# Row tiles ahead of a pair's scores, shifts and values ahead of the choice of experts, and the output bias as a TensorE product, in a fused cross-attention and mixture-of-experts kernel

## The chip, the cores and the metric

One Trainium2 chip, one of its NeuronCores. The metric is the device time of one execution in microseconds, the median of several runs.

## The reference

The input x has 2 batches of 1024 tokens with 256 features. The first half is a gated cross-attention with 16 heads of 16 features over 154 keys of a context:

```python
x = x + tanh(g_xattn) * attention(layernorm(x), ctx, ctx, mask, Wq, bq, Wk, bk, Wv, bv, Wo, bo)
x = x + tanh(g_ffn) * moe(layernorm(x), Wg, W1, b1, W2, b2)
```

`attention` is the usual one: projections with bias, scores over 4, masked keys at -1e9, softmax, values, and `@ Wo.T + bo`. `moe` takes the two best of 8 experts for each token (logits `x @ Wg`), gives each expert at most 538 token rows in order of the tokens, computes `gelu(rows @ W1 + b1) @ W2 + b2` with a hidden size of 1024, and adds the two results with their gate weights. The order of the rows within an expert comes from a running count over all tokens, so a chunk of tokens can be placed only when the counts of the chunks before it are there.

## The kernel before, in words

Each engine has its own program, written out by hand; semaphores tie them together, and the order of the code is the order of the engine. TensorE (PE), VectorE (DVE), ScalarE (ACT), GpSimd (POOL) and SyncE (SP, DMA issue only) each run the same two nested loops: over 4 chunks c of 512 tokens (`NCH`, four row tiles of 128 tokens each), and over 8 pairs j of heads (`PAIRS`). After the loops comes the rest of the last chunk (the tail), and then a loop over the 8 experts.

What one pair (c, j) holds:

- PE `scores(c, j)` (L1143): six products of 512 columns into three PSUM banks; ACT `exps` (L599) takes their exponentials to `p`; DVE `lows` (L745 is the line of its instruction) makes the low bf16 halves `pl`; PE `values(c, j)` (L1155) multiplies both with the values, one pair later; ACT `pv_out` (L606) copies the result to `ou`.
- In pairs 3 to 6 of chunks 0 to 2, the maxima of the next chunk are made beside it. PE `score_rows(c + 1, ...)` (L1119, instructions on L1100 and L1101) computes eight row tiles per pair, for two heads each, into two PSUM banks in turn; DVE `maxes` (L789) reduces each. A bank is free for the next row tile when its maximum has been read. The row tiles read the queries `qs` of the next chunk, which come over a bounce through DRAM (`s_qin`).
- In pair 7 the maxima become the shifts of the exponents: DVE `m_halves` (L803, L804), PE `shift_rows` (L1131), ACT `m_rows`, and a DMA that spreads the row over the pairs.

Beside chunk c runs the rest of chunk c-1, function `post(c - 1, j)` of each engine: `attend` (L817 to L822) at j = 0, the transposes at 1, the output product with `wo` at 2 (PE L1084), then DVE `residual` (L833, `x2 = x + tanh(g) * product`) and the second layernorm, the transposes of its result at 4, the logits at 5, DVE `choose` (L852 to L862) at 6, and at 7 the positions: PE first issues eight filling matmuls (`keep_clock`, L1116, results not used), waits for `msum` of `choose`, and makes the counts (L1203 to L1207); DVE `gate_sum` and `place` (L877 to L885) turn them into row addresses. POOL sends each row tile to its experts with two indirect DMAs per tile (`dispatch`, L485). Chunk 2 is placed in the tail, not at its pair 7. `norm_x(c + 2)` (L750 to L760) of DVE ends chunks 0 and 1; its reciprocal root is made by POOL (L435), whose queue holds two DMAs of `dispatch` ahead of it in chunk 1.

On DVE the order within pair 6 is maxes, lows, choose, and in pair 7 m_halves, lows, gate_sum, place. On PE it is in pair 7 scores(7), shift_rows, filling matmuls and counts, values(6), values(7).

The bias `bo` is spread over 128 partitions (`boB`), scaled by tanh(g) on DVE (L947), and added to all of x by POOL, 4 instructions of 128x256 per chunk (`add_bias`, L443); `residual` waits for them (`s_xb`).

Of the kernel before, what the change touches and what calls it, by code (L numbers as in the profile page):

```python
# [8 lines left out]
BF16 = mybir.dt.bfloat16  # L9
I32 = mybir.dt.int32  # L10
U32 = mybir.dt.uint32
ALU = mybir.AluOpType
# [90 lines left out]
def build(nc, a):  # L103
    ctx = ExitStack()
    with ctx:  # L105
        def sb(name, shape, dt):
            return ctx.enter_context(nc.sbuf_tensor(name, shape, dt))
# [26 lines left out]
        bvB = sb("bvB", [P, D], F32)  # L134
        boB = sb("boB", [P, D], F32)
        wgf = sb("wgf", [P, KD, E], F32)
        wq = sb("wq", [P, KD, D], F32)
# [76 lines left out]
        s_v = sem("s_v")  # L214
        s_ve, s_rstd, s_xn, s_xb = sem("s_ve"), sem("s_rstd"), sem("s_xn"), sem("s_xb")
        s_xt = sem("s_xt")
# [212 lines left out]
        def _(pool):  # L429
# [6 lines left out]

            def add_bias(c):

                pool.wait_ge(s_xn, QT * (c + 1))
                if c == 0:  # L440
                    pool.wait_ge(s_bo, 1)
                for i in range(QT):
                    pool.tensor_tensor(x[:, c * QT + i, :], x[:, c * QT + i, :], boB[:], ALU.add).then_inc(s_xb, 1)  # L443

            def ids(c):
# [4 lines left out]
                pool.tensor_copy(v, tokid[:, c * QT:(c + 1) * QT].unsqueeze(2)).then_inc(s_ids, 1)  # L450

            steps = [0]

            def then(ins):

                steps[0] += 1
                ins.then_inc(s_pool, 1)
                pool.wait_ge(s_pool, steps[0])

# [30 lines left out]
            rsqrt(0, ve, rstd, s_ve, s_rstd)  # L490
            pool.memset(mp[:].rearrange("p a b -> p (a b)").bitcast(U32), 0).then_inc(s_zero, 1)
            pool.dma_start(boB[:], bcast(a["bo"], P)).then_inc(s_side, 16)
            pool.dma_start(trif[:], a["before"]).then_inc(s_side, 16)
# [10 lines left out]
            ids(1)  # L504
            add_bias(0)
            add_bias(1)
            for c in range(NCH):
# [17 lines left out]
                if 1 <= c < NCH - 1:  # L525
                    dispatch(c - 1, range(1, QT))
                    ids(c + 1)
                if c + 2 < NCH:
                    add_bias(c + 2)
            rsqrt(NCH - 1, ve2, rstd2, s_ve2, s_rstd2)  # L530
# [24 lines left out]
        def _(act):  # L555
# [91 lines left out]
            for c in range(NCH):  # L647
                for j in range(PAIRS):
# [5 lines left out]
                    if c + 1 < NCH:  # L654
                        if j == 0:
                            turn("xt", xt, s_xt, c + 1, [(s_ql, 2 * (c + 1))])
                        if j == 1:
                            q_high(c + 1)
                    if c >= 1 and not (c == NCH - 1 and j == 7):
                        post(c - 1, j)  # L660
                    if j == 7 and c + 1 < NCH:
                        m_rows(c + 1)
                    if j >= 1:
                        pv_out(c, j - 1)
                pv_out(c, PAIRS - 1)
            for j in range(PAIRS):
# [61 lines left out]
        def _(dve):  # L728
# [96 lines left out]
            def residual(c):  # L825
                for g in range(2):
                    wait_full(dve, ("wo", c, g))
                    if g == 0:
                        dve.wait_ge(s_xb, QT * (c + 1))
                        if c >= 1:  # L830
                            dve.wait_ge(s_x2out, 16 * c)
# [114 lines left out]
            dve.wait_ge(s_tanh, 1)  # L946
            dve.tensor_scalar(boB[:], boB[:], tgx, None, ALU.mult).then_inc(s_bo, 1)  # L947
            mark(dve.tensor_copy(trib[:], trif[:]))
            mark(dve.memset(onesb[:], 1.0))
            for c in range(NCH):  # L950
                for j in range(PAIRS):
                    if c + 1 < NCH:
                        if j == 1:
                            q_low(c + 1)
                        if 3 <= j <= 6:
                            maxes(c + 1, (2 * j - 6, 2 * j - 5))
                    if j == 7 and c + 1 < NCH:
                        m_halves(c + 1)
# [106 lines left out]
        def _(pe):  # L1065
# [14 lines left out]

            def product(out, lhs, rhs):

                for k in range(KD):
                    mm = pe.matmul(out, lhs(k), rhs(k), start=(k == 0), stop=(k == KD - 1))  # L1084
                return mm
# [86 lines left out]
            def post(c, j):  # L1172
# [4 lines left out]
                if j == 2:  # L1177
                    pe.wait_ge(s_att, KD * (c + 1))
                    if c == 0:
                        pe.wait_ge(s_wo, 16)  # L1180
                    for g in range(2):
                        o = begin(("wo", c, g))
                        for u in range(2):
                            q = slice((2 * g + u) * P, (2 * g + u + 1) * P)
                            mm = product(o[:, u * D:(u + 1) * D], lambda k: att[:, k, q], lambda k: wo[:, k, :])
                        finish(("wo", c, g), mm)
# [62 lines left out]
            for c in range(NCH):  # L1249
                for j in range(PAIRS):  # L1250
                    if j == 0:
                        pe.wait_ge(s_m0, c + 1)
                    if j == 1:
                        pe.wait_ge(s_mrep, 16 * (c + 1))
                    scores(c, j)
                    if c + 1 < NCH:
# [5 lines left out]
                        if j == 1:  # L1262
                            queries(c + 1)
                        if j == 3:
                            pe.wait_ge(s_qin, 48 * (c + 2))
                        if 3 <= j <= 6:
                            for g in range(2 * QT):
                                score_rows(c + 1, (2 * j - 6 + g // QT,), (g % QT,))
                                if g % 2:
                                    values(c, j - 1, (g // 2,))  # L1270
                        if j == 7:
                            shift_rows(c + 1)
                    if c >= 1 and not (c == NCH - 1 and j == 7):
                        post(c - 1, j)
# [10 lines left out]
                    if j >= 1 and not (c + 1 < NCH and 3 <= j <= 6):  # L1285
                        values(c, j - 1)
                values(c, PAIRS - 1)
            keep_clock(10)
# [141 lines left out]
```

## Time and profile before

| | us |
|---|---|
| median of 3 runs | 522.87 |
| the three runs | 522.87, 519.06, 522.98 |
| the profiled execution | 520.16 |
| its span, first to last instruction | 518.3 |
| mean granted TensorE clock | 0.927 of full speed |

Busy time over the span: PE 424.7 us (82%), DVE 327.8 (63%), POOL 164.3 (32%), ACT 157.5 (30%). In a row of the trace the first number is the start in us from the beginning of the span and the second the time to the end of the group; what stands in brackets at the end is the idle time of the engine just before it and what released it. A row of the windows view has the stretch, its length, then the busy us (and instructions) of PE, PEld (weight loads), DVE, ACT and POOL, or of the one engine asked for, the granted clock, the DMA share and GB/s. Two levels of the clock occur: 1.00 in a row is 2.4 GHz, 0.50 is 1.2 GHz.

### The profile page before, as it was taken

The numbers are of one execution on the slowest core, as the hardware profiler recorded it, in microseconds if no ns is written. First come the engines' busy times: TensorE is split into PE (matmuls) and PEld (weight loads), VectorE is DVE, ScalarE is ACT, GpSimd is POOL, SyncE is SP. The second block draws the span as 40 slices with busy tenths as digits, with TensorE's granted clock in tenths as the row PEclk, the third lists the DMA queues.
The fourth block names the chain that finished last, engine by engine and source line by source line (L and its number), as shares of the span: only waits on it lengthen the run. The fifth ranks groups of instructions, "written<-read, shape, count | busy, mean of one in ns | idle before, by whom it ended". The sixth has DMA issues, their size and how long they took to land. (4 is left out here: it accounts for less than half of the span.)

```text
span 518.3 us, 8948 instructions
## 1 busy us (share of the span) xinstructions
PE 424.7 (82%) x3475; PEld 323.1 (62%) x3484; DVE 327.8 (63%) x762; ACT 157.5 (30%) x343; POOL 164.3 (32%) x150
## 2 busy tenths in 40 slices
PE   2797798779869796887704799999999999999890
PEld 2343455456546463665502698888889898989790
DVE  2667788977877767767470484757576656667320
ACT  2203434433334232563000523233232414141400
POOL 5204300410076002700472025161607070527042
PEclk9989979998999887998856999999999999999995
DMA  8492516061724100210223207163636454433021
GB/s 239 103 226 99 146 43 250 19 187 50 286 61 143 41 1 19 84 42 1 72 85 94 86 9 202 41 175 75 167 84 133 117 125 123 93 113 36 9 27 17
DMA packets 45616, 50.85 MB, mean 98 GB/s; under 512 B 10532, under 2 KB 42026, under 8 KB 45348
## 3 DMA queue, kind: packets, MB, share of 16 engines
q1 hardware_dynamic: 25784, 28.76, 18.4%
q0 software_dynamic: 14480, 15.30, 13.8%
q10 hardware_dynamic: 5316, 6.30, 3.7%
q8 instruction: 24, 0.39, 0.3%
q14 instruction: 12, 0.10, 0.1%
HBM read 36.20 MB, written 18.20 MB: 105 GB/s over the span
## 5 line engine op out<-in xcount | busy, mean ns | idle before, releaser
L1354 PE MATMUL ps<-w,p 128*108 128x256 bf16 (+1 forms) x320 | 88.9, 278 | 0.0
L703 ACT ACTIVATE x<-ps,b1c 128x270 f32<-128x270 f32 x112 | 48.1, 482 | 128.8 <-PE ps L1332 128.8
L1352 PE MATMUL ps<-w,x 128*108 128x256 bf16 (+1 forms) x280 | 78.0, 278 | 2.2 <-DVE p L745 2.0
L1353 PE MATMUL ps<-qs,x 128*108 128x256 bf16 (+1 forms) x280 | 76.5, 273 | 0.0
L745 DVE TENSOR_TENSOR p<-x 128x538 bf16<-128x538 f32 x56 | 40.3, 720 | 47.1 <-ACT x L703 47.0
L1332 PE MATMUL ps<-ks,w 128*128 128x270 bf16 x256 | 66.7, 280 | 2.7 <-DVE ks L745 1.9
L1333 PE MATMUL ps<-ks,w 128*128 128x268 bf16 x256 | 65.8, 281 | 0.0
L548 POOL DMA_INDIRECT out_y<-ou,idt x20 | 40.6, 2029 | 79.1 <-DVE ou L1039 60.3
L548 POOL DMA_INDIRECT out_y<-xs,idt x20 | 40.5, 2023 | 72.2 <-DVE xs L1039 65.5
L745 DVE TENSOR_TENSOR pl<-p 103x1536 bf16<-103x1536 f32 x32 | 56.4, 1767 | 9.2 <-ACT p L603 9.2
L789 DVE TENSOR_REDUCE nm<-ps 128x2 f32<-128x308 f32 x96 | 42.8, 475 | 15.3 <-PE ps L1101 11.3
L603 ACT ACTIVATE p<-ps 103x512 f32<-103x512 f32 x96 | 50.6, 601 | 4.1 <-PE ps L1152 2.9
L1100 PE MATMUL ps<-mq,idb 128*128 128x308 bf16 x128 | 40.9, 326 | 11.2 <-DMA qs<-q_high 5.8
L745 DVE TENSOR_TENSOR qs<-w 128x256 bf16<-128x256 f32 x128 | 45.2, 415 | 0.0
L1354 PEld LDWEIGHTS ps<-w,p 128*108 128x108 bf16 (+1 forms) x320 | 40.8, 127 | 0.0
L1101 PE MATMUL ps<-ks,qs 96*128 96x308 bf16 x128 | 40.6, 324 | 0.0
L1116 PE MATMUL ps<-qhl,idb 128*128 128x512 bf16 x83 | 25.9, 466 | 16.1 <-DMA expert_rows<-xs,dsti 15.2
L1151 PE MATMUL ps<-mt,idb 103*103 103x512 bf16 x96 | 38.5, 401 | 0.3 <-ACT qs L577 0.3
L1167 PE MATMUL ps<-vs,p 103*128 103x66 bf16 x384 | 34.6, 199 | 5.1 <-DVE pl L745 3.9
L1352 PEld LDWEIGHTS ps<-w,x 128*108 128x108 bf16 (+1 forms) x280 | 36.3, 130 | 3.9 <-DVE p L745 3.3
L485 POOL DMA_INDIRECT expert_rows<-xs,dsti x32 | 34.3, 1072 | 13.4 <-issue 10.0
L1152 PE MATMUL ps<-qs,ks 128*103 128x512 bf16 x96 | 38.0, 395 | 0.0
(141 smaller groups left out, 770.5 us busy)
## 6 DMA issues: line engine op xcount, KB each, us to landing
w<-in_W SPq DMA_DIRECT2D x12, 1024.0 KB, 7.0
expert_rows<-in_empty POOLq DMA_DIRECT2D x8, 546.4 KB, 5.2
w<-in_W ACTq DMA_DIRECT2D x4, 1024.0 KB, 7.9
xgbuf<-expert_rows SPq DMA_DIRECT2D x7, 438.8 KB
x<-in_x SPq DMA_DIRECT2D x4, 512.0 KB, 5.7
qs<-q_high SPq DMA_DIRECT2D x8, 256.0 KB, 3.8
out_y<-x SPq DMA_DIRECT2D x4, 512.0 KB, 3.4
qs<-q_low SPq DMA_DIRECT2D x4, 256.0 KB, 4.4
```

The source lines that it names most:

```text
L548: pool.indirect_dma_start(out=a["out"], out_offset=bass.IndirectOffsetOnAxis(ap=idt[0:n, e % 2, t:t + 1].bitcast(U32), axis=0), in_=yb[e % ...
L603: act.activation(p32[0:ROWS, n % 2, t, :], ps[0:ROWS, SC[t], :], ACT.Exp, scale=float(DK) ** -0.5).then_inc(sc_free[t], 1)
L703: act.activation(hrow(m)[:, w], ps[:, H_BANK[b], 0:(CA if ch == 0 else CB)], ACT.Gelu_apprx_tanh, bias=b1c[:, par, m:m + 1]).then_inc(h_fr ...
L745: return dve.tensor_tensor(eng_out, full_, hi(full_), ALU.subtract)
L789: dve.tensor_reduce(nm[:, i, 2 * j:2 * j + 2], ps[:, MX[n % 2], 0:2 * KEYS].rearrange("p (h k) -> p h k", h=2), AX.X, ALU.max, negate=True ...
L1100: pe.matmul(o, idb[:], mq[:, qt, 0:2 * KEYS], start=True, stop=False)
L1101: return pe.matmul(o, qs[0:96, c % 2, j, i * P:(i + 1) * P], ks[0:96, b, j, 0:2 * KEYS], start=False, stop=True)
L1332: ma = pe.matmul(ps[:, H_BANK[b0], 0:CA], l, r[:, 0:CA], start=(n == 0), stop=(n == 5))
L1333: mb = pe.matmul(ps[:, H_BANK[b1], 0:CB], l, r[:, CA:CAP], start=(n == 0), stop=(n == 5))
L1352: pe.matmul(o, hh, wh, start=(m == 0), stop=False)
L1353: pe.matmul(o, hh, wl, start=False, stop=False)
L1354: mm = pe.matmul(o, hlo, wh, start=False, stop=(m == HM - 1))
```

## The change

Six edits, in the code of four engines:

1. In pairs 4, 5 and 6 of chunks 0 to 2, PE issues the first two of the eight row tiles ahead of `scores(c, j)`.
2. At pair 3 of these chunks, PE issues eight filling matmuls between `scores(c, 3)` and its wait for `s_qin`.
3. DVE's `m_halves` moves from the start of pair 7 to pair 6, behind the maxes and ahead of `lows` and `choose`.
4. At pair 7, `values(c, 6)` stands ahead of `post(c - 1, 7)` on PE, and `m_rows` and `pv_out(c, 6)` ahead of `post(c - 1, 7)` on ACT.
5. The output bias is split by POOL into three bf16 parts that lie in rows 0, 32 and 64 of a zeroed tensor `bo3`. Ahead of each of the four 256-column blocks of the output product, PE adds a product of all-ones with `bo3`.
6. POOL's 16 `add_bias` instructions, DVE's scaling of `boB` and the wait of `residual` for them go.

```diff
+        bo3 = sb("bo3", [P, D], BF16)
+        bpart = sb("bpart", [P, D], BF16)
...
-            def add_bias(c):
-
-                pool.wait_ge(s_xn, QT * (c + 1))
-                if c == 0:
-                    pool.wait_ge(s_bo, 1)
-                for i in range(QT):
-                    pool.tensor_tensor(x[:, c * QT + i, :], x[:, c * QT + i, :], boB[:], ALU.add).then_inc(s_xb, 1)
+            def split_bias():
+
+                pool.wait_ge(s_side, 16 * 2)
+                for g in range(3):
+                    then(pool.tensor_copy(bpart[:], boB[:]))
+                    row = slice(32 * g, 32 * g + 1)
+                    then(pool.tensor_copy(bo3[row], bpart[row]))
+                    if g < 2:
+                        then(pool.tensor_tensor(boB[:], boB[:], bpart[:], ALU.subtract))
+                pool.memset(bpart[0:1].bitcast(U32), 0).then_inc(s_bo, 1)
...
+            pool.memset(bo3[:].bitcast(U32), 0).then_inc(s_zero, 1)
...
-            add_bias(0)
-            add_bias(1)
+            split_bias()
...
-                if c + 2 < NCH:
-                    add_bias(c + 2)
...
@@ ScalarE, the loop over the pairs
-                    if c >= 1 and not (c == NCH - 1 and j == 7):
+                    if c >= 1 and j < 7:
                         post(c - 1, j)
                     if j == 7 and c + 1 < NCH:
                         m_rows(c + 1)
                     if j >= 1:
                         pv_out(c, j - 1)
+                    if 1 <= c < NCH - 1 and j == 7:
+                        post(c - 1, j)
...
@@ VectorE
-                        dve.wait_ge(s_xb, QT * (c + 1))
...
-            dve.tensor_scalar(boB[:], boB[:], tgx, None, ALU.mult).then_inc(s_bo, 1)
...
-                    if j == 7 and c + 1 < NCH:
+                    if j == 6 and c + 1 < NCH:
                         m_halves(c + 1)
...
@@ TensorE
-            def product(out, lhs, rhs):
+            def product(out, lhs, rhs, first_=True):
 
                 for k in range(KD):
-                    mm = pe.matmul(out, lhs(k), rhs(k), start=(k == 0), stop=(k == KD - 1))
+                    mm = pe.matmul(out, lhs(k), rhs(k), start=(first_ and k == 0), stop=(k == KD - 1))
...
+                        pe.wait_ge(s_bo, 1)
                     for g in range(2):
                         o = begin(("wo", c, g))
                         for u in range(2):
                             q = slice((2 * g + u) * P, (2 * g + u + 1) * P)
-                            mm = product(o[:, u * D:(u + 1) * D], lambda k: att[:, k, q], lambda k: wo[:, k, :])
+                            pe.matmul(o[:, u * D:(u + 1) * D], onesb[:], bo3[:], start=True, stop=False)
+                            mm = product(o[:, u * D:(u + 1) * D], lambda k: att[:, k, q], lambda k: wo[:, k, :],
+                                         first_=False)
...
+                    ahead = 2 if c + 1 < NCH and 4 <= j <= 6 else 0
+                    for g in range(ahead):
+                        score_rows(c + 1, (2 * j - 6,), (g,))
                     scores(c, j)
...
                         if j == 3:
+                            keep_clock(8)
                             pe.wait_ge(s_qin, 48 * (c + 2))
                         if 3 <= j <= 6:
                             for g in range(2 * QT):
-                                score_rows(c + 1, (2 * j - 6 + g // QT,), (g % QT,))
+                                if g >= ahead:
+                                    score_rows(c + 1, (2 * j - 6 + g // QT,), (g % QT,))
                                 if g % 2:
                                     values(c, j - 1, (g // 2,))
                         if j == 7:
                             shift_rows(c + 1)
-                    if c >= 1 and not (c == NCH - 1 and j == 7):
+                    if c >= 1 and j < 7:
                         post(c - 1, j)
...
                     if j >= 1 and not (c + 1 < NCH and 3 <= j <= 6):
                         values(c, j - 1)
+                    if 1 <= c < NCH - 1 and j == 7:
+                        post(c - 1, j)
```

How instructions stand on an engine, before and after. PE, chunk 1, from the end of pair 4 into pair 5 (L1078 are the transposes of `post(0, 4)`, L1151 and L1152 the scores, L1100 and L1101 a row tile, L1167 and L1168 the values). Before:

```order
L1078 MATMUL ps<-idf,xs 128x128 x8
L1151 MATMUL ps<-mt,idb 103x512
L1152 MATMUL ps<-qs,ks 103x512
...
L1100 MATMUL ps<-mq,idb 128x308
L1101 MATMUL ps<-ks,qs 128x308
...
L1167 MATMUL ps<-vs,p 128x66
```

After (L1081, L1154 and L1155, L1103 and L1104, L1170 are the same in this order):

```order
L1081 MATMUL ps<-idf,xs 128x128 x8
L1103 MATMUL ps<-mq,idb 128x308
L1104 MATMUL ps<-ks,qs 128x308
...
L1154 MATMUL ps<-mt,idb 103x512
L1155 MATMUL ps<-qs,ks 103x512
...
L1170 MATMUL ps<-vs,p 128x66
```

Two row tiles have moved from behind the three score products to ahead of them; the other six stay behind.

DVE, chunk 1, pairs 6 and 7 (nm the maxima, pl the low halves, L852 to L862 `choose`, L803 and L804 `m_halves`, L867 `gate_sum`). Before:

```order
L789 TENSOR_REDUCE nm<-ps 128x2 x8
L745 TENSOR_TENSOR pl<-p 103x1536
L852 TENSOR_REDUCE l<-lg 128x4
...
L862 TENSOR_TENSOR msum<-m 128x32
L803 CAST mp<-nm 128x4x16
L804 TENSOR_TENSOR mp<-nm,mp 128x4x16
L745 TENSOR_TENSOR pl<-p 103x1536
L867 TENSOR_SCALAR gr<-gx 128x4
```

After:

```order
L794 TENSOR_REDUCE nm<-ps 128x2 x8
L808 CAST mp<-nm 128x4x16
L809 TENSOR_TENSOR mp<-nm,mp 128x4x16
L750 TENSOR_TENSOR pl<-p 103x1536
L856 TENSOR_REDUCE l<-lg 128x4
...
L866 TENSOR_TENSOR msum<-m 128x32
L750 TENSOR_TENSOR pl<-p 103x1536
L871 TENSOR_SCALAR gr<-gx 128x4
```

The two instructions of the shifts now stand ahead of the low halves and the choice; nothing else has moved here.

PE, chunk 1, pair 7, after the scores (L1131 the shifts, L1116 the filling matmuls, L1203 and L1207 the counts). Before:

```order
L1131 MATMUL ps<-idb,mp 128x128 x4
L1116 MATMUL ps<-qhl,idb 128x512 x8
L1203 MATMUL ps<-msum,trib 128x32
L1207 MATMUL ps<-msum,onesb 128x8
...
L1167 MATMUL ps<-vs,p 128x66
L1168 MATMUL ps<-vs,pl 128x66
```

After:

```order
L1134 MATMUL ps<-idb,mp 128x128 x4
L1170 MATMUL ps<-vs,p 128x66
L1171 MATMUL ps<-vs,pl 128x66
...
L1119 MATMUL ps<-qhl,idb 128x512 x8
L1209 MATMUL ps<-msum,trib 128x32
L1213 MATMUL ps<-msum,onesb 128x8
```

The 24 products of `values(1, 6)` have moved from behind the counts to ahead of the filling matmuls.

## Rows read from the trace of the kernel before

**Rows 1.** Windows by stage: chunks 0, 1 and 2, the tail, the experts.

```profile
44.30:92.10 47.80, 39.54 (x349) 24.32 (x350) 37.85 (x81) 19.73 (x39) 11.16 (x16) 0.93 0.44 146
92.10:148.20 56.10, 46.20 (x394) 29.56 (x391) 45.31 (x97) 21.16 (x43) 12.46 (x18) 0.94 0.41 129
148.20:208.40 60.20, 49.04 (x399) 30.66 (x397) 43.19 (x94) 21.12 (x43) 19.68 (x22) 0.89 0.17 53
...
238.50:283.90 45.40, 22.90 (x117) 13.94 (x118) 20.09 (x75) 3.25 (x8) 19.55 (x29) 0.67 0.21 71
283.90:518.30 234.40, 212.20 (x1808) 191.32 (x1808) 134.20 (x328) 66.83 (x161) 81.04 (x40) 0.97 0.39 90
```

**Rows 2.** Windows, line L789 alone, one pair each: length, DVE busy, clock.

```profile
64.74:69.83 5.09, 3.83 (x8) 0.50 0.00 0
114.90:119.88 4.98, 3.73 (x8) 0.50 0.16 52
172.00:176.83 4.83, 3.72 (x8) 0.65 0.00 0
184.47:188.39 3.92, 3.46 (x8) 1.00 0.02 4
```

**Rows 3.** Timeline of PE, first row tile of pair 3, chunks 0 and 1.

```profile
64.03 0.44 PE L1100 MATMUL ps<-mq,idb 128*128 128x308 bf16 x1 [3.69 <-DMA qs<-q_high]
115.44 0.44 PE L1100 MATMUL ps<-mq,idb 128*128 128x308 bf16 x1 [2.10 <-DVE nm L789]
```

**Rows 4.** Timeline of DVE, start of the maxes at the borders of pairs.

```profile
78.19 1.88 DVE L789 TENSOR_REDUCE nm<-ps 128x2 f32<-128x308 f32 x4 [0.97 <-PE ps L1101]
122.27 3.90 DVE L789 TENSOR_REDUCE nm<-ps 128x2 f32<-128x308 f32 x8 [0.73 <-PE ps L1101]
135.33 0.86 DVE L789 TENSOR_REDUCE nm<-ps 128x2 f32<-128x308 f32 x2 [1.42 <-PE ps L1101]
184.48 3.90 DVE L789 TENSOR_REDUCE nm<-ps 128x2 f32<-128x308 f32 x8 [0.52 <-PE ps L1101]
192.91 3.99 DVE L789 TENSOR_REDUCE nm<-ps 128x2 f32<-128x308 f32 x8 [2.87 <-PE ps L1101]
```

**Rows 5.** Timeline of PE and DVE at the ends of chunks 1 and 2.

```profile
143.95 0.40 PE L1131 MATMUL ps<-idb,mp 128*128 128x128 bf16 x4 [3.73 <-DVE mp L804]
153.15 1.09 PE L1078 MATMUL ps<-idf,xn 128*128 128x128 f32 x8 [2.17 <-DVE xn L760]
201.63 0.61 PE L1131 MATMUL ps<-idb,mp 128*128 128x128 bf16 x4 [3.73 <-DVE mp L804]
202.46 3.19 PE L1116 MATMUL ps<-qhl,idb 128*128 128x512 bf16 x7 [0.22 <-issue]
205.90 0.23 DVE L877 TENSOR_TENSOR pmk<-ps,m 128x64 f32<-128x64 f32 x1 [2.35 <-PE ps L1207]
209.01 0.55 DVE L817 RECIPROCAL rd<-ou 128x64 f32<-128x64 f32 x1 [2.02 <-ACT ou L612]
```

**Rows 6.** Timeline: POOL's bias adds, and DVE beside and without them.

```profile
95.81 4.66 POOL L443 TENSOR_TENSOR x<-x,boB 128x256 f32<-128x256 f32 x4 [1.50 <-DVE xn L760]
98.25 1.64 DVE L822 TENSOR_TENSOR at<-at,rd 128x1024 f32<-128x1024 f32 x1
154.73 1.22 DVE L822 TENSOR_TENSOR at<-at,rd 128x1024 f32<-128x1024 f32 x1
```

**Rows 7.** Timeline: output product and residual; two 128x256 products of the experts.

```profile
109.67 0.75 DVE L833 SCALAR_TENSOR_TENSOR x<-ps,small,x 128x512 f32<-128x512 f32 x1 [0.20 <-PE ps L1084]
...
489.76 0.27 PE L1353 MATMUL ps<-qs,x 128*108 128x256 bf16 x1
489.87 0.28 PE L1354 MATMUL ps<-w,p 128*108 128x256 bf16 x1
```

**Rows 8.** Windows, all engines, TensorE at either clock: PE, PEld, DVE, ACT, POOL, PEclk.

```profile
153.10:168.60 15.50, 14.45 (x106) 9.90 (x106) 11.89 (x15) 8.04 (x16) 10.63 (x10) 1.00 0.45 140
140.20:143.90 3.70, 0.02 (x1) 0.00 (x0) 3.29 (x17) 0.96 (x3) 0.20 (x1) 1.00 0.02 8
```

More of the change, by code:

```diff
@@ L214, in build @@
         s_v = sem("s_v")
-        s_ve, s_rstd, s_xn, s_xb = sem("s_ve"), sem("s_rstd"), sem("s_xn"), sem("s_xb")
+        s_ve, s_rstd, s_xn = sem("s_ve"), sem("s_rstd"), sem("s_xn")
         s_xt = sem("s_xt")
@@ L435, in rsqrt, with then @@
                 pool.tensor_tensor(out[:], src[:], half[:], ALU.pow).then_inc(done, 1)
-            def add_bias(c):
-                pool.wait_ge(s_xn, QT * (c + 1))
-                if c == 0:
-                    pool.wait_ge(s_bo, 1)
-                for i in range(QT):
-                    pool.tensor_tensor(x[:, c * QT + i, :], x[:, c * QT + i, :], boB[:], ALU.add).then_inc(s_xb, 1)
+            steps = [0]
+            def then(ins):
+                steps[0] += 1
+                ins.then_inc(s_pool, 1)
+                pool.wait_ge(s_pool, steps[0])
+            def split_bias():
[7 more added lines that the diff above has]
+                pool.memset(bpart[0:1].bitcast(U32), 0).then_inc(s_bo, 1)
             def ids(c):
@@ L450, in ids @@
                 pool.tensor_copy(v, tokid[:, c * QT:(c + 1) * QT].unsqueeze(2)).then_inc(s_ids, 1)
[L452 to L458, printed above, removed]
             def bases(c):
```

## The prediction

> **What bounds the kernel now.** I read the windows by stage first, then the low clock, then the waits where one chunk passes into the next. [Rows 1] part the span. The experts take 234.4 us with PE busy for 212.2; the change touches nothing in them, so they shift as a whole. The tail takes 45.4 us, the three chunks with maxes 47.8, 56.1 and 60.2. In these neither PE (39.5, 46.2, 49.0 busy) nor DVE (37.9, 45.3, 43.2) fills its stage: the bound passes between the two. The reader is to see in [rows 1] that chunk 2 has more length and less DVE work than chunk 1, and the lowest clock of the three, 0.89: it holds waits that chunk 1 lacks.
>
> Next, the pairs with maxes. With the clock at 1.00, eight maxes take 3.92 us and follow each other without a gap, DVE being the bound; at pair 3 of each chunk they take 5.09, 4.98 and 4.83 us with the clock at 0.50, 0.50 and 0.65, and there PE is the bound [rows 2]. Each time PE had been idle just before: 3.69 us for the queries from DRAM in chunk 0; in chunk 1, after a short wait and two row tiles, 2.10 us until DVE read the first bank [rows 3]. At the later borders of pairs DVE waits for PE, 0.52 to 2.87 us, because the score products (and at two of them the transposes or logits) stand ahead of the first row tile [rows 4]. Last, the ends of chunks: PE idles 3.73 us for the shifts, which DVE makes only after its choice of experts; in chunk 2 it then runs the filling at half clock, DVE waits 2.35 us for the counts, and 2.02 us more for values(2, 7), which stand behind them [rows 5].
>
> **The change part by part.** All sums are against the profiled execution, 520.16 us; its span is 518.3 and 1.9 lie around it. It was 2.7 us below the median of 522.87.
>
> *Filling at pair 3.* PE is busy through 8 more products instead of idle. If this keeps the clock at 1.00, the eight maxes of pair 3 take 3.92 instead of 5.09, 4.98 and 4.83: 1.17 + 1.06 + 0.91 = 3.1 us gained. Bounds: 3.1, and 0 if the clock falls all the same. I take 3.1: the stretch of PE without work shrinks to some 2.1 us in chunk 0 and less in the others, and an idle of 2.17 us ahead of 153.15 [rows 5] left the clock at 1.00 in the 15.5 us behind it [rows 8]. The filling itself costs nothing: it lies beside the bounce in chunk 0 and beside DVE's second layernorm in chunks 1 and 2, where DVE frees the first bank only at 115.44 [rows 3]; without that cover it would cost some 1.6 us a chunk, half of the 3.19 that it takes at half clock [rows 5].
>
> *Two row tiles ahead.* DVE then finds two tiles when it comes from the low halves, and two maxes fill 2 x 3.92/8 = 0.98 us. But PE's work up to the third tile is the same as before, so the gain is not the idle time: behind the score products come the values of one tile and a row tile. At half clock two row tiles and one tile of values take 5.09/4 = 1.27 us [rows 2], so 0.64 at full clock, and about 0.5 for what lies there. So 0.98 - 0.5, some 0.4 us at a border where PE is late, and 0 where it isn't. That makes 0.4 at 78.19, 135.33, 184.48 and one more like it in chunk 1: 1.6. The 0.73 at 122.27 comes from scores still at half clock, so it goes with the clock: 0.7. The 2.87 at 192.91 is partly half clock too, behind the logits; between 0.4 and its whole I take 0.8. Sum 3.1; bounds 0 and the sum of the idle times, 0.97 + 0.73 + 1.42 + 0.52 x 2 + 2.87 = 7.0. The price is that the second tile waits for the last max of the pair before, so scores(j) and the exponentials start up to 0.8 us later; DVE asks for those only after eight maxes.
>
> *Shifts and values first, at the end of a chunk.* DVE's work is the same, only its order differs: the low halves of pairs 6 and 7 and the choice come 0.4 us later or at the same time. PE gets the shifts at once, makes values(6) while DVE chooses, then the filling, and waits for msum; the counts are done while DVE makes the low halves of pair 7. In chunk 2 `place` no longer waits 2.35 us, and values(7) can start when their low halves are there, so `attend` follows `place` within some 0.25 us instead of 2.02: 2.35 + 2.02 - 0.25 = 4.1 us. In chunk 1 `place` hardly waited and `attend` stands behind norm_x: 0. In chunk 0 there is no choice: 0. Bounds 0 and 4.4. What is late next: DVE's own chain; behind the move ACT's gate_exp comes after pv_out(6), which is done before the choice ends.
>
> *What this does to PE at the start of chunk 2.* Before, values(7), scores(2, 0) and six filling products ended 2.17 us before the transposes that need norm_x [rows 5]. Now they end some 1.7 us sooner against DVE, as they no longer follow the counts, so PE idles about 3.9 us. An idle of 3.73 us left the clock at 1.00 once (140.2 to 143.9, [rows 8]) and at half the other time [rows 5]; I expect it to fall. Behind it PE is the bound (14.45 of 15.50 us busy, [rows 8]). If it falls for a stretch of about 5 us, as at two of [rows 2], half of that is lost less the idle part: I take -2.0, bounds 0 and -2.5. The Trainium skill, "TensorE: Matmul & The Clock Gate", section "HAM oscillation — how this bites in real kernels", warns of just this: bursts of matmuls parted by long waits each start again at the low clock. By that rule the fall is certain and the sum keeps this term; if this case went as at 140.2, the sum would be 2.0 better.
>
> *Bias on PE.* Four products of 128x256 bf16 more per output product, 16 in all. Successive ones of this shape start 0.11 us apart (489.76 and 489.87, [rows 7]): 0.43 us a chunk. `residual` already waits 0.20 us for PE [rows 7], DVE, norm and all that follows hang on it, in chunks 1 to 3 and in the tail: 4 x 0.43 = -1.7. Bounds: two of each four hidden by the first residual, -0.9; the whole 0.28 us of each, -4.5.
>
> *Bias off POOL.* In chunk 0 the adds cost nobody. At 95.81 they run beside `attend`: L822 takes 1.64 there and 1.22 without them [rows 6], 0.42 on one instruction, and three or four of DVE's lie beside. But the low halves of the queries, next on DVE, wait for PE and ACT: I take +0.3, bounds 0 and 4 x 0.42 = 1.7. By the Trainium skill, "SBUF — State Buffer", "Who interferes with whom", a DVE instruction with two SBUF inputs and a POOL instruction that reads SBUF block each other, so all of DVE's time there would come back: the sum would be up to 1.4 better. The split into three parts has nine POOL instructions in place of eight adds, long before their first use. No DMA is added or moved; SP's queue is as it was.
>
> Sum: 3.1 + 3.1 + 4.1 - 2.0 - 1.7 + 0.3 = 6.9 us gained; 520.16 - 6.9 = 513.3. Against the median it is 522.87 - 6.9 = 516.0. The runs scatter over 3.9 us, and I can't say on which side the next falls, so I take the middle, 514.6.
>
> **The rivals.** *The clock falls at pair 3 all the same.* For it: in chunk 0 there are still 2.1 us without work. Against: 2.17 us ahead of 153.15 did no harm. It takes away 3.1 and the 0.7 at 122.27: gain 3.1, 517.1 in the profiled execution's terms. *The end of chunk 2 doesn't do what it says:* PE stays at half clock there, values(6) and the filling take twice as long, the counts come as late as before. For it: the 3.19 of the filling. Against: PE starts this row 3 us sooner. It takes the 4.1: 517.4. *Slower than before:* the idle of 3.9 us at the start of chunk 2 brings the clock down and it doesn't come back through transposes, queries, scores and output product, 14.45 us of PE work that is the path [rows 8]: 8.9 gained without the clock's term, 14.45 lost, 525.7. It decides from 8.9 us of full-speed work done at half clock, some 18 us in that state; the longest of [rows 2] is 5.1 us. *Better than forecast:* the clock holds there, 8.9 gained: 511.3.
>
> **How the numbers follow.** Forecast 0.68, clock falls at pair 3 0.13, end of chunk 2 fails 0.08, slower 0.04, better 0.07. A measurement of this kernel can tell about 1%, 5.2 us, from no change. Forecast and better case lie mostly beyond it, the two middle rivals within: faster 0.71, within 1% 0.25, slower 0.04. The range leaves 2 in 10 outside: 509.5 to 519.5.
>
> **What would show it.** Right: clock near 1.00 and eight maxes in 3.9 us at pair 3 of each chunk; DVE's idle at borders under 1 us; in chunk 2 no wait of L877's successor and `attend` right behind `place`; chunk 0 shorter by about 1.6 us, chunk 1 by 2 to 3, chunk 2 by about 4 with 2 us lost at its start; output products 0.4 us longer. Wrong: a low clock for more than one stretch at chunk 2's start, counts that still come late, or `residual` later than by 0.5 us.

## The result: no gain, in the median 0.7% longer

The changed kernel took 527.22 us (median of 4: 524.0 to 531.64) against 521.56 us of the kernel before beside it (median of 4), ratio 1.0114, 95% interval 1.0078 to 1.015. The forecast was 514.6 us with a range to 519.5. Measured once more in five rounds, it took 524.71 us in the median (8 executions, 515.75 to 528.48) against 521.72, with a ratio of 0.9942, interval 0.9892 to 0.9992. A ratio leaves out executions more than 1.5% above the fastest of the same kernel; for a kernel that scatters as widely as this one it drops the slow ones (five of the eight here), so the median of all executions stands beside it. The median of the 12 executions of both measurements is 525.4 us, 0.7% above the 521.7 of the kernel before, and 10 of the 12 lie above that. So the forecast gain of 6.9 us did not come; that the kernel is slower by a full per cent is not shown. One kernel's executions differ by 2 to 14 us, and in the profiles the half clock does not always come in the same places.

The profiled execution took 524.0 us with a span of 522.2 (before 520.16 and 518.3). Windows by stage of the changed kernel, in the columns of [rows 1]: chunks 0, 1 and 2, chunk 3, the tail, the experts.

```profile
45.33:93.18 47.85, 41.01 (x356) 24.60 (x357) 37.22 (x80) 20.28 (x39) 9.51 (x17) 0.96 0.47 149
93.18:145.32 52.14, 46.09 (x408) 29.14 (x405) 41.87 (x92) 21.01 (x43) 6.90 (x11) 1.00 0.43 136
145.32:203.75 58.43, 49.39 (x412) 31.09 (x409) 43.49 (x97) 21.56 (x43) 13.68 (x18) 0.94 0.19 55
203.75:241.90 38.15, 31.20 (x300) 22.77 (x297) 21.78 (x30) 18.46 (x38) 11.67 (x13) 0.82 0.13 43
241.90:289.34 47.44, 24.25 (x124) 14.64 (x122) 20.02 (x75) 3.13 (x8) 19.56 (x29) 0.68 0.20 68
289.34:522.20 232.86, 210.73 (x1809) 189.72 (x1808) 133.94 (x328) 66.83 (x161) 81.27 (x40) 0.98 0.40 91
```

Chunk 3 of the kernel before, which the rows ahead of the prediction left out:

```profile
208.40:238.50 30.10, 25.03 (x293) 18.40 (x291) 21.37 (x27) 18.00 (x38) 10.11 (x9) 0.98 0.15 54
```

Chunk 1 is 4.0 us shorter than in [rows 1], chunk 2 1.8, and chunk 3 8.0 us longer, at a clock of 0.82 instead of 0.98. That is the reader's first clue: the largest loss stands in a stage in which the change moved nothing but four small products. The rest: chunk 0 starts 1.0 us later and is as long as before, the tail is 2.0 us longer and the experts 1.5 shorter. All this adds up to 3.9 us, the difference of the two spans.

What the forecast asked for at pair 3 and at the end of chunk 2 did happen. The eight maxes of pair 3 in chunk 0 take 3.89 us at full clock (5.09 and 0.50 in [rows 2]); DVE goes from `place` (pmk) to `attend` (rd) of chunk 2 without a wait. DVE of the changed kernel:

```profile
67.43 3.89 DVE L794 TENSOR_REDUCE nm<-ps 128x2 f32<-128x308 f32 x8 [0.79 <-PE ps L1104]
...
203.17 0.20 DVE L881 TENSOR_TENSOR pmk<-ps,m 128x64 f32<-128x64 f32 x1
204.37 0.55 DVE L822 RECIPROCAL rd<-ou 128x64 f32<-128x64 f32 x1
```

`attend` stood at 209.01 in [rows 5], so at the end of chunk 2 the changed kernel is 4.6 us ahead. All of this and more goes in chunk 3. DVE, POOL and PE there, in the changed kernel:

```profile
217.86 0.17 DVE L760 TENSOR_SCALAR ve<-mv 128x4 f32<-128x4 f32 x1
219.73 0.19 POOL L463 COPY xs<-tokid 128x4 int32<-128x4 int32 x1 [2.46 <-DMA expert_rows<-xs,dsti]
219.89 1.04 POOL L437 TENSOR_TENSOR rstd<-ve,half 128x4 f32<-128x4 f32 x1
220.97 1.38 DVE L765 TENSOR_SCALAR xs<-x,mv,rstd 128x256 f32<-128x256 f32 x4 [2.94 <-POOL rstd L437]
222.41 1.09 PE L1081 MATMUL ps<-idf,xs 128*128 128x128 f32 x8 [3.12 <-DVE xs L765]
225.83 0.63 PE L1155 MATMUL ps<-qs,ks 128*103 128x512 bf16 x1
227.96 3.42 PE L1087 MATMUL ps<-wgf,att 128*128 128x8 f32 x16
```

and the same in the kernel before:

```profile
220.90 0.19 POOL L450 COPY xs<-tokid 128x4 int32<-128x4 int32 x1 [1.53 <-DMA expert_rows<-xs,dsti]
222.05 0.17 DVE L755 TENSOR_SCALAR ve<-mv 128x4 f32<-128x4 f32 x1
222.31 1.04 POOL L435 TENSOR_TENSOR rstd<-ve,half 128x4 f32<-128x4 f32 x1 [1.21 <-DVE ve L755]
224.82 1.09 PE L1078 MATMUL ps<-idf,xs 128*128 128x128 f32 x8 [1.35 <-DVE xs L760]
```

Read them by the order on POOL. `ids(3)` (the COPY) stands ahead of the reciprocal root of chunk 2's second layernorm and waits until the transfers of `dispatch(1)` have landed. Before, it started 1.15 us ahead of the variance `ve`. In the changed kernel `ve` comes 4.19 us sooner, the copy only 1.17 us sooner: it is 1.87 us behind the variance, and now it holds up the root. PE, which waits for `xs`, is idle for 3.12 instead of 1.35 us. Behind that the granted clock is at 0.50, and a score product takes 0.63 instead of 0.38 us, the logits 3.42. Windows of the changed kernel:

```profile
216.00:220.00 4.00, 3.28 (x36) 1.97 (x34) 1.95 (x9) 3.85 (x8) 1.24 (x4) 1.00 0.57 198
...
224.00:228.00 4.00, 3.93 (x31) 2.76 (x32) 1.68 (x2) 1.77 (x4) 0.00 (x0) 0.50 0.02 4
228.00:232.00 4.00, 4.00 (x32) 4.00 (x31) 1.76 (x1) 0.80 (x2) 0.00 (x0) 0.50 0.00 0
232.00:236.00 4.00, 4.00 (x36) 2.64 (x34) 0.00 (x0) 2.18 (x4) 0.00 (x0) 0.50 0.00 0
```

The scores of pair 4 start 4.19 us sooner than before (217.79, before 221.98), those of pair 7 3.41 us later (236.44, before 233.03): 7.6 us lost in three pairs. In the kernel before the clock is 1.00 from 220 to 236.

### The profile page after: what moved, and what is told of

Same layout as the page of the kernel before. It is cut to its first block and busy times, and to the rows that moved or that the text cites. A ratio compares the mean times of both kernels' runs of the same rounds, so it can differ in the third digit from the quotient of the medians.

```text
span 522.2 us, 9029 instructions
## 1 busy us (share of the span) xinstructions
PE 433.6 (83%) x3524; PEld 328.0 (63%) x3524; DVE 324.3 (62%) x761; ACT 158.6 (30%) x343; POOL 152.6 (29%) x144
## 5 line engine op out<-in xcount | busy, mean ns | idle before, releaser
L794 DVE TENSOR_REDUCE nm<-ps 128x2 f32<-128x308 f32 x96 | 41.5, 472 | 11.2 <-PE ps L1104 6.6
L1103 PE MATMUL ps<-mq,idb 128*128 128x308 bf16 x128 | 38.0, 303 | 6.7 <-DMA qs<-q_high 3.0
L1119 PE MATMUL ps<-qhl,idb 128*128 128x512 bf16 x116 | 30.5, 414 | 15.0 <-DMA expert_rows<-xs,dsti 15.0
L1170 PE MATMUL ps<-vs,p 103*128 103x66 bf16 x384 | 34.1, 198 | 9.8 <-DVE pl L750 9.8
L1154 PE MATMUL ps<-mt,idb 103*103 103x512 bf16 x96 | 40.6, 423 | 0.3 <-ACT qs L580 0.3
L1155 PE MATMUL ps<-qs,ks 128*103 128x512 bf16 x96 | 39.6, 412 | 0.0
L1170 PEld LDWEIGHTS ps<-vs,p 103*128 103x128 bf16 x384 | 29.3, 101 | 15.5 <-DVE pl L750 12.8
```

The lines of the kernel that those rows point to most:

```text
L794: dve.tensor_reduce(nm[:, i, 2 * j:2 * j + 2], ps[:, MX[n % 2], 0:2 * KEYS].rearrange("p (h k) -> p h k", h=2), AX.X, ALU.max, negate=True ...
L1154: pe.matmul(o, idb[0:ROWS, 0:ROWS], mt[:, t, q0:q0 + QC], start=True, stop=False)
L1170: pe.matmul(o, hi(p32[0:ROWS, n % 2, t, q]), v, start=(t == 0), stop=False)
```

## The experiments

Theory A: the new order at the ends of chunks 1 and 2 brings DVE ahead of POOL, which opens idle stretches on PE (start of chunk 2, and pair 4 of chunk 3), and the half clock behind them costs more than the order gives. Each kernel was measured in five rounds beside the kernel before.

**Each edit alone.** The kernels are the one before with edits 3 and 4 (the order), with edit 1 (row tiles), with edit 2 (filling, measured twice), with edits 5 and 6 (bias).

> The kernel before with edits 3 and 4 alone (shifts at pair 6, values(6) ahead of the choice). Theory A, the clock falls behind idle stretches that the earlier ends of chunks 1 and 2 open (start of chunk 2, and pair 4 of chunk 3, where POOL makes the reciprocal root only after dispatch): about 4 us gained by the end of chunk 2, then 2 lost at the start of chunk 2 and 7 to 8 in chunk 3, so slower than before by about 5 us, ratio 1.01. Rival B, the loss of the whole change is its bias products: this kernel keeps the forecast 4.1 - 2.0 = 2 us gained, ratio 0.996. Rival C, no edit alone does it: ratio 1.00.

> The kernel before with edit 1 alone (two row tiles ahead of the scores at pairs 4 to 6). All theories: 2 to 3 us gained over chunks 0 to 2, ratio 0.995. If less arrives, chunk 3 took it: the clock windows of chunk 3 then show 0.50 beyond pair 4.

> The kernel before with edit 2 alone (eight filling products at pair 3). The maxes of pair 3 take 3.9 us in each chunk and 3.1 us are gained, ratio 0.994. Rival: the gain goes again at the next borders, because DVE and POOL are not ahead, ratio 1.00.

> The kernel before with edits 5 and 6 alone (bias on TensorE, no adds on POOL). Theory A: 1.4 us lost, ratio 1.003 (0.45 us in each of four output products, 0.3 given back). Rival B, the bias is what makes the whole change slower: 5 us or more lost, ratio 1.01.

> The kernel before with edit 2 alone, once more: its first measurement gave 7 us (0.9865) where its profile and the forecast show 2.2 to 3.1 us. If the gain is what the profile shows: ratio 0.994. If the filling also keeps low clock away elsewhere in most executions: 0.987 again, and the mean clock of the executions 0.94 to 0.95 against 0.925 of before.

| edits on the kernel before | median us | ratio, 95% |
|---|---|---|
| 3, 4 | 522.78 | 1.0005 (0.998 to 1.0031) |
| 1 | 520.72 | 0.9967 (0.9939 to 0.9995) |
| 2 | 515.93 | 0.9865 (0.9816 to 0.9913) |
| 2, again | 517.13 | 0.988 (0.9846 to 0.9913) |
| 5, 6 | 520.24 | 0.9984 (0.9955 to 1.0013) |

No edit alone is measurably slower. The product of the four ratios is 0.982 to 0.984, some 9 us faster, and the whole gains nothing: the loss lies in how the edits meet. Rival B falls only as a cost that the bias has by itself; beside the other edits the bias does cost several us (last part of this section). The order alone gains in its profile what was forecast: its lag behind the kernel before goes from 5.03 us at the scores of pair 7 of chunk 2 to 0.87 at those of chunk 3. But it loses 4.6 us in the first two pairs of chunk 2 and 3.9 in pairs 4 to 6 of chunk 3. It came out even, which is rival C's number and not the 1.01 of theory A: the stages moved the way that theory A said, its net size was wrong. The filling was worth 5 to 6 us, not 3.1. The mean clock of all executions was 0.945 and 0.940, against 0.926 and 0.925 of the kernel before; the profiles don't show where all of that comes from.

**The whole change, less or mended in one place.**

> The changed kernel without edits 3 and 4: before plus row tiles ahead, filling at pair 3 and the bias on TensorE. These three alone measured 0.9967, 0.9865 and 0.9984. Theory A (the new order at the ends of chunks opens the idle stretches behind which the clock falls): their product, ratio 0.982, some 512 us. Rival D (the three edits spoil each other, the order is innocent, as alone it measured 1.0005): ratio 1.01, as for the whole change.

> The whole change without edits 5 and 6 (bias added by POOL as before). Theory A: about the changed kernel's time less 1 us, ratio to before 1.009. Rival B (with the new order the longer output product is what pushes TensorE's idle stretches over the edge): ratio 1.000 or below.

> The whole change, with 18 instead of 6 filling products behind scores(c, 0) in chunks 1 and 2, and 12 more ahead of the transposes of the layernorm's result in pair 4 of chunk 3. The waits stay as they are, only TensorE is busy in them. Theory A: the clock stays at 1.00 in both places, 2 + 7.6 us gained on the changed kernel, ratio to before 0.993. Rival E: the half clock comes all the same, ratio 1.01.

```diff
-                                keep_clock(6)
+                                keep_clock(18)
...
+                    if c == NCH - 1 and j == 4:
+                        keep_clock(12)
                     if c >= 1 and j < 7:
                         post(c - 1, j)
```

> The whole change, with POOL making the reciprocal root of chunk 2's second layernorm ahead of ids(3) instead of behind its wait for the dispatch of chunk 1. The root starts at 218.1 instead of 219.89, TensorE's idle stretch of 3.12 us ahead of the transposes of chunk 3, pair 4, shrinks to about 1.3. Theory A: the half clock from 224 to 237 goes, 7 to 9 us of the changed kernel's time with it, ratio to before 0.994 to 0.998. Rival E (the low clock there does not come from this idle stretch): 1 to 2 us gained on the changed kernel, ratio 1.008.

```diff
-                if c >= 1:
+                if 1 <= c < NCH - 1:
                     rsqrt(c - 1, ve2, rstd2, s_ve2, s_rstd2)
...
                     dispatch(c - 1, range(1, QT))
+                    if c == NCH - 2:
+                        rsqrt(c, ve2, rstd2, s_ve2, s_rstd2)
                     ids(c + 1)
```

| the whole change, and | median us | ratio, 95% |
|---|---|---|
| nothing (second measurement) | 524.71 | 0.9942 (0.9892 to 0.9992), 3 of 8 executions |
| without edits 3, 4 | 521.55 | 0.9971 (0.9941 to 1.0002) |
| without edits 5, 6 | 519.47 | 0.9933 (0.9902 to 0.9963) |
| filling in both idle stretches | 514.95 | 0.9862 (0.9834 to 0.9891) |
| root ahead of `ids(3)` | 518.18 | 0.9895 (0.9856 to 0.9934) |

Two kernels settle chunk 3; both came out faster than theory A's numbers for them (0.994 to 0.998, and 0.993). With the root moved, it starts 0.26 us after its variance, PE is idle for 1.35 us, and the low clock is gone. POOL, PE and windows of that kernel:

```profile
220.16 1.04 POOL L437 TENSOR_TENSOR rstd<-ve,half 128x4 f32<-128x4 f32 x1 [0.85 <-DVE ve L762]
221.88 0.19 POOL L463 COPY xs<-tokid 128x4 int32<-128x4 int32 x1 [0.69 <-DMA expert_rows<-xs,dsti]
222.67 1.10 PE L1083 MATMUL ps<-idf,xs 128*128 128x128 f32 x8 [1.35 <-DVE xs L767]
226.41 1.84 PE L1089 MATMUL ps<-wgf,att 128*128 128x8 f32 x16
```

```profile
224.00:228.00 4.00, 3.66 (x46) 3.19 (x47) 2.52 (x3) 2.41 (x5) 0.00 (x0) 1.00 0.02 4
228.00:232.00 4.00, 4.00 (x63) 2.97 (x62) 2.00 (x2) 3.01 (x7) 0.00 (x0) 1.00 0.00 0
```

The filling leaves DVE's wait for the root as it was (the root still starts 1.9 us after its variance) and only makes PE busy in it. DVE, POOL and windows of the filled kernel:

```profile
220.56 0.17 DVE L760 TENSOR_SCALAR ve<-mv 128x4 f32<-128x4 f32 x1
222.45 1.04 POOL L437 TENSOR_TENSOR rstd<-ve,half 128x4 f32<-128x4 f32 x1
```

```profile
224.00:228.00 4.00, 3.03 (x38) 2.08 (x37) 4.00 (x5) 1.48 (x3) 0.00 (x0) 1.00 0.01 4
228.00:232.00 4.00, 4.00 (x48) 3.40 (x47) 2.01 (x2) 2.38 (x6) 0.00 (x0) 1.00 0.00 0
```

The clock stays at 1.00 up to 256, and the kernel's median is 10 us below the changed one's. From the scores of pair 4 to those of pair 7 it takes 12.69 us, where the changed kernel takes 18.65 and the kernel before 11.05: of the 7.6 us the wait itself costs 1.6, the clock 6.0. Rival E falls. (Its profiled execution, 523.55 us, was the slowest of its seven: chunk 0 starts 4.0 us later in it, and 3 us more went behind chunk 3.)

The other two kernels went against theory A. Without edits 3 and 4 the time was neither the 0.982 of theory A nor the 1.01 of rival D: the three other edits together gain next to nothing, so they don't simply add up, and the order costs some 3 to 4 us on top of them (521.55 to 525.4). Without the bias on TensorE the ratio was 0.9933, which is rival B's number and not theory A's 1.009. Its profile shows the low clock in chunk 3 all the same (logits 3.42 us), so the bias isn't needed for that; but it costs time beside the other edits, and the last part of this section comes back to it.

**The changed kernel again, both roots moved, and the root held up in the kernel before.**

> The changed kernel once more, to see whether its 1.0114 comes back beside the same runs of before as the next three. Theory A: ratio 1.01 with the half clock in chunk 3 again in the profile. Theory F (the result depends on where the low clock happens to fall, and the first four executions fell badly): ratio 0.995 to 1.005, and a wide scatter of single executions.

> The kernel before, with two POOL instructions of 128x256 (some 2.3 us, results not used) between the variance of chunk 2's second layernorm and its root: TensorE's idle stretch ahead of the transposes of chunk 3, pair 4, grows from 1.35 to about 3.6 us. Theory A: half clock behind it as in the changed kernel, 2.3 plus up to 7.6 us lost, ratio 1.012 to 1.018. Rival E: 2.3 us lost, ratio 1.004.

```diff
+        spare = sb("spare", [P, D], F32)
...
+                if c == NCH - 1:
+                    pool.wait_ge(s_ve2, c)
+                    for _ in range(2):
+                        then(pool.tensor_tensor(spare[:], boB[:], boB[:], ALU.add))
                 if c >= 1:
                     rsqrt(c - 1, ve2, rstd2, s_ve2, s_rstd2)
```

The changed kernel's second profile has the same picture: PE idle for 2.99 us at 220.65, half clock from 224 to 232, 7.5 us lost from pair 4 to pair 7. Its executions scatter over 13 us, so theory F is right in part: how dear the idle stretches are differs from one execution to the next. But five of its eight executions took 524 us or more, as all four of the first measurement did; the missing gain was no mere bad luck.

The late root in the kernel before took 527.75 us, 6.0 above the kernel before beside it, ratio 1.009 (1.0052 to 1.0128). The two additional instructions were shorter than expected and held the root up by only 1.4 us. PE and windows:

```profile
226.88 1.09 PE L1083 MATMUL ps<-idf,xs 128*128 128x128 f32 x8 [2.73 <-DVE xs L765]
232.44 3.42 PE L1089 MATMUL ps<-wgf,att 128*128 128x8 f32 x16
```

```profile
224.00:228.00 4.00, 1.24 (x9) 0.86 (x8) 2.56 (x5) 1.31 (x3) 1.33 (x2) 1.00 0.00 0
228.00:232.00 4.00, 3.45 (x29) 2.39 (x30) 2.16 (x2) 1.82 (x5) 0.00 (x0) 0.50 0.00 0
232.00:236.00 4.00, 4.00 (x24) 3.90 (x23) 1.76 (x1) 1.13 (x3) 0.00 (x0) 0.50 0.02 4
236.00:240.00 4.00, 4.00 (x36) 2.64 (x34) 0.00 (x0) 1.85 (x5) 0.00 (x0) 0.50 0.00 0
```

Its lag behind the kernel before grew from 0.7 to 7.9 us between the scores of pairs 4 and 7: 1.4 us more of wait, 7.2 us of loss in this profile. That is the loss of the changed kernel made in a kernel that has none of its edits.

> The whole change with POOL's order mended in two places: the root of chunk 2's second layernorm ahead of ids(3), and in chunk 1 the root of norm_x(3) ahead of the first two transfers of dispatch(0). DVE then waits some 1.2 us instead of 2.71 for the second root and TensorE's idle stretch at the start of chunk 2 shrinks from 4.00 to about 2.5. Theory A: 1.5 us plus most of the 2 us of half clock there on top of the kernel with one root moved (0.9895), ratio 0.984. Rival E: the half clock comes after 2.5 us too, ratio 0.987.

> The same with the bias added by POOL as before (edits 1 to 4 and both roots). If the bias products cost what they take (0.45 us in each of four output products), this is 1.4 us faster than the kernel with both roots moved, ratio 0.981. Rival B (they cost 1.8%, as inside the whole change): with the idle stretches gone that difference stays, ratio 0.97.

> The kernel before with both roots moved and nothing else. Theory A: chunk 2's root was not late there (it started 0.25 us after its variance), so only the root of norm_x(3) helps, 1 to 1.5 us, ratio 0.997. Rival H (POOL's order is worth its 1.4 to 2.5% in any kernel, and explains nothing about the change): ratio 0.985.

> Edits 1 and 2 and both roots moved, bias on POOL, with the ends of the chunks in the old order (no edits 3 and 4). Against the kernel with edits 1 to 4 and both roots (0.9781) it shows what the new order is worth once the idle stretches are short. Theory A: the forecast term of 4.1 us comes out, this kernel is slower by it, ratio 0.986. Rival G: the new order is worth nothing, as it measured alone (1.0005), ratio 0.978.

> Edits 1 to 4, both roots, bias on POOL, and 14 instead of 6 filling products at the start of chunk 2. In the kernel without the additional filling TensorE was idle there for 2.53 us and scores and queries behind it ran partly at half clock, 1.7 us lost. Theory A: these come back, ratio 0.975. Rival: the filling gives nothing that can be told, ratio 0.978.

The second root's edit, in POOL's loop:

```diff
-                    dispatch(c - 1, range(1))
                 if c + 2 < NCH:
                     rsqrt(c + 2, ve, rstd, s_ve, s_rstd)
                 if 1 <= c < NCH - 1:
+                    dispatch(c - 1, range(1))
                     dispatch(c - 1, range(1, QT))
```

| both roots moved, and | median us | ratio, 95% |
|---|---|---|
| edits 1 to 6 | 515.01 | 0.9854 (0.9814 to 0.9894) |
| edits 1 to 4 | 510.26 | 0.9781 (0.9745 to 0.9816) |
| edits 1, 2 | 515.32 | 0.9859 (0.9826 to 0.9892) |
| no edit | 522.48 | 1.001 (0.998 to 1.004) |
| edits 1 to 4, 14 filling products at the start of chunk 2 | 509.53 | 0.9732 (0.9694 to 0.977) |

Here theory A was tested where it could have failed. POOL's order gives nothing in the kernel before (rival H falls) and 10 us in the changed one (515.01 against 524.71). With it, edits 3 and 4 are worth 5.1 us in the medians (515.32 to 510.26), where they were worth nothing alone: rival G falls and the forecast's term of 4.1 us is there. The idle stretch at the start of chunk 2 was 4.00 us with the half clock behind it. PE and windows of the changed kernel there:

```profile
152.11 1.97 PE L1081 MATMUL ps<-idf,xn 128*128 128x128 f32 x8 [4.00 <-DVE xn L765]
```

```profile
148.00:152.00 4.00, 0.11 (x1) 0.00 (x0) 1.54 (x5) 0.00 (x0) 3.19 (x5) 0.97 0.20 69
152.00:156.00 4.00, 3.89 (x15) 3.03 (x16) 3.97 (x6) 2.21 (x4) 3.14 (x3) 0.61 0.28 100
```

With the second root moved it is 2.4 us. It left the clock at 1.00 in one kernel and, with the bias on POOL, at 0.61 in the other (its stretch was 2.37 us long; the expectation says 2.53). The times of the two kernels with edits 1 to 6 and 1 to 4 (0.9854 and 0.9781) lie between the numbers of the theories and decide nothing there. With 14 filling products it went at full clock. Windows of that kernel, which has the lowest median of all, from pair 7 of chunk 1 on:

```profile
148.00:156.00 8.00, 7.00 (x38) 4.10 (x39) 6.62 (x8) 4.44 (x9) 6.17 (x6) 1.00 0.28 101
156.00:164.00 8.00, 7.95 (x77) 6.09 (x75) 5.76 (x12) 4.27 (x9) 4.61 (x6) 1.00 0.62 165
216.00:236.00 20.00, 16.11 (x186) 12.13 (x188) 12.73 (x22) 8.17 (x19) 0.00 (x0) 1.00 0.01 2
```

The intervals of the last two kernels with edits 1 to 4 overlap, so what the filling adds is not shown by the times alone.

**What the bias costs beside the other edits.**

> The whole change with both roots moved (0.9854) and POOL's split of the bias moved from the start of chunk 0 to its pair 4. The bias on TensorE cost 0.7% more there than its adds on POOL, 3.8 us where 1.4 was forecast. If the split beside the first low halves of chunk 0 makes the difference: ratio 0.981. Rival (the products themselves, and what they push later, make it): ratio 0.985.

> The kernel before with edits 1 and 2 (without the new order, without the bias on TensorE). With the bias on TensorE this was 0.9971. If the bias costs what its products take, 1.4 to 1.8 us: ratio 0.994. If it costs more beside the other edits, as in the pairs measured so far (0.9 to 1.0% in the medians): ratio 0.985.

With the split moved: 514.98 us, 0.9854 (0.9815 to 0.9893), as without; the split is not it. Edits 1 and 2 alone: 517.62 us, 0.9905 (0.9884 to 0.9927), against 521.55 with the bias as well. That lies between the two numbers expected. So three pairs, with and without it, differ by 3.9 to 5.2 us in the medians, where alone it cost nothing that can be told. In the profiles `residual` waits 0.65 instead of 0.20 us for the second half of each output product, 0.45 in each of four. DVE of the changed kernel, chunk 1:

```profile
110.97 0.75 DVE L837 SCALAR_TENSOR_TENSOR x<-ps,small,x 128x512 f32<-128x512 f32 x1 [0.65 <-PE ps L1087]
```

The rest of the cost, 2 to 3 us, is not explained. Two of the three pairs of profiles show where it stands: from the scores of pair 0 to those of pair 2 in chunk 0 the kernels with the bias on TensorE took 12.94 and 12.93 us, those without it 9.79 both times. PE at the transposes there, with both roots moved: with the bias on TensorE, without it, and in the kernel of edit 1 alone.

```profile
47.61 1.97 PE L1083 MATMUL ps<-idf,xn 128*128 128x128 f32 x8 [2.06 <-DVE xn L767]
47.77 1.10 PE L1082 MATMUL ps<-idf,xn 128*128 128x128 f32 x8 [1.90 <-DVE xn L764]
48.18 1.97 PE L1078 MATMUL ps<-idf,xn 128*128 128x128 f32 x8 [1.90 <-DVE xn L760]
```

It is the half clock again, behind an idle stretch that is 0.16 us longer beside the split. The third row shows that it also comes without the split and without the bias on TensorE, and in the second profile of the changed kernel it did not come here. With one profile of each kernel, that the bias brings it more often is a guess.

## Why the prediction was wrong, step by step

**The step that failed** is "What is late next: DVE's own chain", in the part on shifts and values, together with "No DMA is added or moved" in the part on the bias; chunk 3 has no term in the sum. The working asked what DVE meets next on its own queue, and followed PE's wait at the start of chunk 2; it did not follow the 4.1 us into chunk 3, where DVE asks POOL for a root that stands behind `ids(3)` and the landing of `dispatch(1)`. The slack there was 1.15 us, in a row that the prediction didn't read. The order moved the variance 4.2 us forward and POOL's copy 1.2, so the root came late, PE idled 3.12 us, and 7.6 us went in half clock. The sum of 6.9 less these 7.6 would have been 0.7 us of loss; in the profiled execution the loss was 3.8. The other 3.1 are the net of smaller misses, among them 1.6 in chunk 0, which was to be shorter by that; 1.0 ahead of it; 2.0 in the tail, where two of the four blocks of the output product ran at half clock (1.83 and 1.85 instead of 1.03 us); and against them chunk 1, which gained more than forecast, and the experts.

**The slower rival** named the right mechanism in the wrong place: an idle stretch, the clock down, a long stretch of PE work behind it, at the start of chunk 2. There the forecast itself held: 4.00 us idle where about 3.9 was worked out, and the clock fell, for one stretch (0.97 and 0.61 in the windows from 148 to 156; 0.71, 0.50 and 0.94 from 148 to 160 in the second profile). From the scores of pair 0 to those of pair 2 of chunk 2 the changed kernel took 3.3 us longer than before, 4.6 in the second profile. 1.8 of this stays in the filled kernel at full clock and is about what the end of chunk 1 had gained; the clock took the rest, 1.5 and 2.8 us, where the term was 2.0 and its bound 2.5. With 0.04 this family of cases got far too little.

**Shifts and values:** the sum of 4.1 held, 4.16 alone in the profile and 5.1 in the medians once POOL's order was mended. In chunk 1 too the order gained, 1.7 us from the scores of pair 7 to those of chunk 2, where 0 was forecast; it went again in the longer idle stretch behind them.

**Filling at pair 3:** the mechanism held in all three chunks (eight maxes in 3.89, 3.89 and 3.88 us), the size of 3.1 was too small (5 to 6 us in the medians, measured alone). The row at 115.44 in [rows 3] is the third row tile of its pair, as the working says, and not the first. **Two row tiles:** 3.1 forecast, 1.8 us alone by the ratio (0.9967, of 522). At the borders two maxes now run ahead of the wait, as forecast, but the waits themselves hardly shrank: 0.92, 0.47, 1.16 and 0.46 us for the 0.97, 0.52, 1.42 and 0.52 of the kernel before, and 2.30 at 193.56, again at low clock, for the 2.87.

**Bias:** the rows came out as forecast (0.45 against 0.43 us for the four products of a chunk), and 1.22 instead of 1.64 us for the product in `attend` of chunk 1 [rows 6]. The Trainium skill, "SBUF — State Buffer", section "Who interferes with whom", says that a DVE instruction with two SBUF inputs and a POOL instruction that reads SBUF shut each other out; the trace agrees, on POOL's subtraction beside the low halves and without them:

```profile
49.28 2.06 POOL L455 TENSOR_TENSOR boB<-boB,bpart 128x256 f32<-128x256 f32 x1
52.34 0.67 POOL L455 TENSOR_TENSOR boB<-boB,bpart 128x256 f32<-128x256 f32 x1
```

The low halves themselves ran from 49.01 to 50.81. What the bias cost beside the other edits was more than its products (above).

The Trainium skill, "TensorE: Matmul & The Clock Gate", section "HAM oscillation — how this bites in real kernels", warns that work behind a long wait starts at the low clock. The changed kernel's traces agree at both places where it lost: half clock behind 4.00 and 3.12 us without work, and behind 4.02 and 2.99 us in its second profile. It is a danger, not a certainty: 3.73 us once left the clock at 1.00 [rows 8], and 2.4 us and 1.90 us went both ways.

## What to carry to other kernels

Where an edit brings one engine forward by some us, list every later point at which that engine asks another for something, with the slack that the trace shows there; the first whose slack is smaller than the gain is the next wait, be it a stage further on. Price such a wait by the clock behind it, not by its length: here 1.4 us of wait cost 7.2 us in the profile and 6.0 in the medians. And an engine that serves two masters (here POOL, with transfers and a tiny root on the path) should do the tiny thing ahead of anything that waits for a transfer to land. Where nothing is late, as in the kernel before, this gains nothing (ratio 1.001).

## What the hardware showed that was not expected

A stretch of half clock need not be short. At pair 3 it lasts about the 5 us of a pair [rows 2]; in chunk 3, with PE busy for 3.93, 4.00 and 4.00 of each 4 us, it went on for 12 us. And short idle stretches are not safe: behind 1.90 us at the start of chunk 0 the same eight transposes took 1.10 us in one kernel and 1.97 in another. Last, edits that measured -0.3, -1.3, -0.2 and 0.0% alone came to +1.1% together in one measurement and -0.6% in the other, and edits 1 and 2 without the others measured 0.9905 where the product of their ratios is 0.983 to 0.985: in this kernel the ratios of parts can't be multiplied.
